# A recommendation tower on one core: the first two tables of the first macro looked up in f32, unsplit

### Which function is being tuned?

```python
# batch 2048; 27 tables: 10 of 1000 rows, 8 of 1250, 8 of 12500, 1 of 125000; 128 wide, f32
e = stack([tbl_f[ids[:, f]] for f in range(27)], axis=1)     # 2048 x 27 x 128
dot = einsum('bnd,bmd->bnm', e, e)                           # all pairs of features
z = dot.reshape(2048, 27 * 27)[:, idx]                       # the 351 pairs i < j
h = concatenate([z, dense_ctx], axis=1)                      # + 16 dense inputs
h = maximum(h @ W_top1 + b_top1, 0.0)                        # 367 -> 512
h = maximum(h @ W_top2 + b_top2, 0.0)                        # 512 -> 256
y = h @ W_top3
```

### What was edited?

The first pair of tables (`WHOLE` is 2 tables) is looked up in the first macro straight from the loaded f32 tables, with one f32 matmul for each chunk; it waits for the tables' arrival in place of their split. The two tables are rounded later by ScalarE, and VectorE makes their rests after the loop over the first five pairs; the second macro's lookup waits for them. The ids of four pairs are spread before the first lookup (two before). ScalarE's order of shifts and roundings is changed to fit, and tables 7 to 10 arrive in the places of tables 2, 3, 4 and 5 (before: 0, 1, 3 and 2).

```diff
-        PLACE = [0, 1, 2, 3, 4, 5, 6, 0, 1, 3, 2]
+        PLACE = [0, 1, 2, 3, 4, 5, 6, 2, 3, 4, 5]
...
+        WHOLE = GROUPS[0][1]
...
-                if m == 0:
-                    pe.wait_ge(lo_made, k + n)
+                if m == 0 and k < WHOLE:
+                    for i in range(n):
+                        pe.wait_ge(table_in[k + i], 32)
+                elif m == 0:
+                    pe.wait_ge(lo_made, k + n - WHOLE)
+                elif m == 1 and k < WHOLE:
+                    pe.wait_ge(first_lo_made, WHOLE)
...
+                            if m == 0 and k < WHOLE:
+                                last = nc.tensor.matmul(half, coming[k + i][:, c, :], seen.bitcast(f32),
+                                                        start=(c == 0 and i == 0), stop=(c == CHUNKS[k] - 1),
+                                                        skip_group_check=True)
+                                continue
...
-            spread_ids(0)
-            spread_ids(1)
-            for g in range(EARLY):
-                look_up(0, g)
-                spread_ids(g + 2)
+            for g in range(4):
+                spread_ids(g)
+            look_up(0, 0)
+            spread_ids(4)
+            look_up(0, 1)
+            spread_ids(5)
+            look_up(0, 2)
+            look_up(0, 3)
...
             shift_ids(0, 0)
-            round_table(0)
-            round_table(1)
             shift_ids(0, 1)
+            shift_ids(0, 2)
             round_table(2)
             round_table(3)
-            shift_ids(0, 2)
+            shift_ids(0, 3)
             round_table(4)
             round_table(5)
             copy_looked_up(0, 0)
-            shift_ids(0, 3)
+            round_table(0)
+            shift_ids(0, 4)
             round_table(6)
             round_table(7)
             copy_looked_up(0, 1)
-            shift_ids(0, 4)
+            round_table(1)
             round_table(8)
             copy_looked_up(0, 2)
             round_table(9)
...
-            for g in range(NGR - 1):
+            make_hot(0, 0)
+            for g in range(1, NGR - 1):
                 make_hot(0, g, 0, 2)
                 make_rest(2 * g)
                 make_rest(2 * g + 1)
                 make_hot(0, g, 2)
+            for k in range(WHOLE):
+                make_rest(k)
```

More of the change, by code:

```diff
@@ L181, in build @@
         table_in = [sem(f"table_in{k}") for k in range(NO)]
+        WHOLE = GROUPS[0][1]
+        first_hi_made, first_lo_made = sem("first_hi_made"), sem("first_lo_made")
         hi_made = sem("hi_made")
@@ L236, in load_table @@
                 if PLACE[k] in PLACE[:k]:
-                    sp.wait_ge(lo_made, PLACE.index(PLACE[k]) + 1)
+                    sp.wait_ge(lo_made, PLACE.index(PLACE[k]) - WHOLE + 1)
                 rows_of = tables[one_hot[k]].rearrange("(p c) d -> p c d", c=CHUNKS[k])
@@ L277, in _ @@
                 load_ids(1, g)
-            sp.wait_ge(lo_made, NO)
+            sp.wait_ge(lo_made, NO - WHOLE)
             load_weights()
@@ L547, in round_table @@
                 act.wait_ge(table_in[k], 32)
-                nc.scalar.copy(table_hi[k][0:ROWS_P, :, :], coming[k]).then_inc(hi_made, 1)
+                nc.scalar.copy(table_hi[k][0:ROWS_P, :, :], coming[k]
+                               ).then_inc(first_hi_made if k < WHOLE else hi_made, 1)
             def copy_turned(t, first=0, last=None):
@@ L700, in make_rest @@
             def make_rest(k):
-                dve.wait_ge(hi_made, k + 1)
+                if k < WHOLE:
+                    dve.wait_ge(first_hi_made, k + 1)
+                else:
+                    dve.wait_ge(hi_made, k - WHOLE + 1)
                 nc.vector.tensor_tensor(table_lo[k][0:ROWS_P, :, :], coming[k],
-                                        table_hi[k][0:ROWS_P, :, :].bitcast(f32), ALU.subtract).then_inc(lo_made, 1)
+                                        table_hi[k][0:ROWS_P, :, :].bitcast(f32), ALU.subtract
+                                        ).then_inc(first_lo_made if k < WHOLE else lo_made, 1)
             def make_hot(m, g, first=0, last=None):
```

### Where does the old version spend its time?

How to read it: one execution, slowest core, us unless ns; L and a number is a source line. 1 busy time by engine, 2 the same in 40 slices (tenths; PEclk the granted TensorE clock), 3 DMA queues, 4 the chain that set the end, 5 groups by cost and what they waited for, 6 DMA issues and landing times.

```text
span 360.9 us, 13652 instructions
## 1 busy us (share of the span) xinstructions
PE 348.7 (97%) x6180; PEld 312.8 (87%) x6180; DVE 241.5 (67%) x271; ACT 163.3 (45%) x345; POOL 256.3 (71%) x272
## 2 busy tenths in 40 slices
PE   4899999999999999999999999999999999998987
PEld 1778988999999999999899889999999899996876
DVE  4797997889087944989277962889548890971321
ACT  5478636463427444462535535282342734351402
POOL 6788777777777777777777777777777777777300
PEclk9999999999999999999999999999999999999999
DMA  7995448344232423344232522424332442222100
GB/s 208 257 264 133 109 104 224 82 113 118 53 84 82 119 70 81 85 113 112 58 84 57 143 70 53 114 82 119 84 81 55 121 95 53 55 58 56 34 4 1
DMA packets 17545, 35.08 MB, mean 97 GB/s; under 512 B 5778, under 2 KB 7067, under 8 KB 17488
## 3 DMA queue, kind: packets, MB, share of 16 engines
q0 software_dynamic: 8384, 17.19, 19.7%
q1 hardware_dynamic: 8560, 16.76, 17.5%
q10 hardware_dynamic: 544, 0.27, 0.3%
HBM read 34.19 MB, written 0.01 MB: 95 GB/s over the span
## 4 chain that ended last, share of the span: by engine, by line
PE 92%; DVE 5%; ACT 1%; issue 1%; DVEq 0%
PE look L362 25%; PE look L364 22%; PE prod L384 14%; PE mlp L397 11%; PE look L342 7%; PE mlp L403 7%; DVE table_lo L702 3%; PE look L463 2%; PE mlp L392 2%; DVE hot L715 1%; PE prod L333 1%; PE mlp L442 1%; ACT shifted L574 1%; PE look L403 1%; ACT emb L583 0%
## 5 line engine op out<-in xcount | busy, mean ns | idle before, releaser
L313 POOL DMA_INDIRECT rows<-in_tbl,index x262 | 255.3, 974 | 80.9 <-issue 78.3
L715 DVE TENSOR_SCALAR hot<-shifted 125x1056 fp32r<-125x1056 f32 (+3 forms) x185 | 195.6, 1104 | 79.1 <-PE look L364 70.5
L362 PE MATMUL look<-hot,table_hi 125*128 125x256 f32 x690 | 176.9, 295 | 4.0 <-DVE table_lo L702 3.4
L364 PE MATMUL look<-hot,table_lo 125*128 125x256 f32 x690 | 168.4, 282 | 0.0
L362 PEld LDWEIGHTS look<-hot,table_hi 125*128 125x128 f32 x690 | 131.0, 190 | 13.5 <-DVE table_lo L702 7.8
L364 PEld LDWEIGHTS look<-hot,table_lo 125*128 125x128 f32 x690 | 131.3, 190 | 0.2
L574 ACT ACTIVATE shifted<-id_rows,shifts 125x512 f32<-125x512 int32 (+1 forms) x78 | 50.8, 705 | 43.7 <-DVE hot L715 42.4
L583 ACT COPY emb<-look 128x256 f32<-128x256 f32 (+1 forms) x90 | 33.7, 463 | 70.3 <-PE look L364 47.9
L384 PEld LDWEIGHTS prod<-emb 128*26 128x26 f32 x4096 | 44.3, 103 | 13.6 <-issue 2.6
L384 PE MATMUL prod<-emb 128*26 128x26 f32 x4096 | 54.2, 191 | 1.2 <-issue 0.7
L397 PE MATMUL mlp<-feats_t,w_sb 128*128 128x256 f32 x168 | 39.0, 385 | 0.9 <-DVE feats_t L723 0.9
(11 more groups left out here) (52 smaller groups left out, 96.8 us busy)
## 6 DMA issues: line engine op xcount, KB each, us to landing
id_rows<-in_ids_t SPq DMA_DIRECT2D x35, 256.0 KB
rows<-in_tbl,index POOLq DMA_INDIRECT x262
emb<-in_tbl SPq DMA_DIRECT2D x5, 448.0 KB
byj<-in_tbl SPq DMA_DIRECT2D x2, 448.0 KB
w_sb<-in_tbl SPq DMA_DIRECT2D x2, 448.0 KB
emb<-in_tbl SPq DMA_DIRECT2D x1, 560.0 KB
id_rows<-in_ids_t SPq DMA_DIRECT2D x4, 128.0 KB
w_sb<-in_w SPq DMA_DIRECT2D x2, 256.0 KB
```

What stands on the lines that cost most here:

```text
L313: nc.gpsimd.indirect_dma_start(out=rows[r][:, i * DIM:(i + 1) * DIM], out_offset=None, in_=tables[order[first + i]], in_offset=bass.Indire ...
L362: nc.tensor.matmul(half, table_hi[k + i][0:ROWS_P, c, :], seen, start=(c == 0 and i == 0), stop=False, skip_group_check=True)
L364: last = nc.tensor.matmul(half, table_lo[k + i][0:ROWS_P, c, :], seen, start=False, stop=(c == CHUNKS[k] - 1), skip_group_check=True)
L715: nc.vector.tensor_scalar(hot[x % HOTS][0:ROWS_P, 0:pieces * PIECE].rearrange("p (a b) -> p a b", b=PIECE), shifted[use % 2][0:ROWS_P, 0:p ...
```

### What were the times without the change?

| what | value |
|---|---|
| time, median of 3 | 362.9 us |
| time of the profiled execution | 362.72 us |
| its span | 360.9 us |
| granted TensorE clock over the span | 1.00 |
| PE busy | 348.7 us (97%) |
| DVE busy | 241.5 us (67%) |
| ACT busy | 163.3 us (45%) |
| chain that ended last: PE | 92% |
| chain that ended last: DVE | 5% |

### What was expected?

TensorE and VectorE handing work to each other bound the first 40 us, then nearly all TensorE. +0.4 (pair) + 1.0 (late rounding) - 0.8 (slack) is +0.6 quick, about +3 slow; weighed about +1: 363.9 us, range 361.9 to 366.4.

### Did it help?

The kernel now needs 1.1% more time.

The changed kernel took 366.62 us (median of 6 runs, 364.46 to 369.42) beside 362.87 us for the kernel before on the same chip: a ratio of 1.0111, 95% interval 1.0065 to 1.0158. It is slower by about 4 us.

A forecast was written before the change was run, and what follows sets the result against it.

The forecast's parts named there:

- the term for the first pair of tables: Pair 0's lookup on TensorE: f32 ends at 16.1 us instead of 15.7 at the quick pace, +0.4 us.
- The start of the f32 lookup: Pair 0 on TensorE: no wait for rests but two more spreads ahead; start about 8.9 us, 1.2 us earlier.
- The price of the f32 lookup: Pair 0's 16 f32 matmuls at 0.45 us cost 7.2 us; 2 to 3 us later if the first third runs slow.
- The sums: Whole kernel: +0.6 us at TensorE's quick pace, about +3 us at the slow pace, weighed to about +1 us.
- The late rounding: ScalarE shifts pair 4's ids before rounding tables 6 and 7; the shift waits for pair 2's one-hots: +1.0 us.
- The two spreads missing later: Between later lookups: two spreads fewer give TensorE about 2 us it can't use while VectorE sets the period.
- The rests of tables 0 and 1: VectorE: 2.4 us of rests fall into its 2.87 us wait before table 10's rest; 0.8 us slack regained there.
- The way to the other side: Start of kernel: unbroken spreads bring the quick pace early, rounding isn't late; about 362.0 us; faster 0.22, same 0.28.

### Why was the prediction wrong?

The direction was right, slower; the forecast of 363.9 us (361.9 to 366.4) was too low beside 366.62 us. The step that failed is the term for the first pair of tables, which the sum put at +0.4 us at TensorE's quick pace: in the trace the pair ended 4.0 us later than before the change (19.75 us against 15.74).

The main cause of the loss is the slow pace of TensorE over the first 15 us, through the four spreads (f32 matmuls over 6 rows that spread the ids over the partitions) and the first 5 us of the f32 lookup, so that the f32 lookup took 9.7 us where the split one took 5.6, without starting earlier. This is shown: with the same spreads over 128 rows, 122 of them zeros, the f32 lookup took 6.9 us, the second pair started at 16.99 us in place of 20.80, and the kernel took 362.61 us, 0.9980 of the time before (0.9958 to 1.0003) in place of 1.0111. The same edit on the kernel before changed nothing (1.0002); there the granted clock was at 0.50 again by the time its split lookup began, after a wait of 3.35 us.

- **The start of the f32 lookup.** The prediction put it at 8.9 us, 1.2 us earlier than before. It was 10.03 us, 0.1 us earlier. The two spreads that were moved ahead cost 1.8 us each at the slow pace, where the prediction's start leaves 1.1 us for each; together they are about as long as the wait for the rests that they replaced (3.44 us). With the spreads and ScalarE's shifts put back the lookup did start early, at 8.72 us, and the kernel took 363.99 us, 1.0026 of the time before (0.9997 to 1.0056).
- **The price of the f32 lookup: the step that failed.** The prediction had 7.2 us at the quick pace and 2 to 3 us more if a third ran slow. The lookup took 9.72 us, 2.5 us above the quick price; with the 1.1 us of the late start this makes the 4.0 us in place of +0.4. Both prices were near (9.2 to 10.2 us slow; quick, 6.91 us with 128-row spreads); the weighing of the two was wrong. The sums, +0.6 us quick and +3 us slow, were weighed to about +1, which gives the slow pace about one chance in six, and no reason stands beside that weight. The prediction's way to a kernel that isn't slower says that unbroken spreads bring the quick pace early. They didn't: seven microseconds of 6-row spreads left the pace slow, until about 15 us. The sum for the slow case, about +3 us, was near the +3.75 us of the medians. The term lies on the path nearly one for one: with 8 of the 16 f32 matmuls left out the kernel took 363.53 us (ratio 1.0000, 0.9972 to 1.0028).
- **The late rounding.** The prediction had 1.0 us for ScalarE's shift of pair 4's ids ahead of the rounding of tables 6 and 7. The trace has VectorE waiting 0.71 us, but the order was worth more: with tables 6 and 7 rounded ahead of the shift the kernel took 364.83 us (1.0050, 1.0027 to 1.0074), about 2 us less than the change, with intervals that overlap a little. The mechanism was right and the size was not: TensorE's wait before the fourth pair was then 1.16 us in place of 1.96, and the granted clock stayed at 1.00 in all 12 runs, while the change itself showed a mean of 0.995 in 4 of 6, and its trace a fall to 0.50 for 3.4 us. An estimate of what that fall costs, from the trace of the change: 15 records 0.21 us apart in place of 0.12, or about 1.4 us. That this makes up the rest of the 2 us isn't shown. Nor does the cost add to that of the slow start: with the 128-row spreads VectorE still waited 0.58 us for the rounding and the clock fell in the trace, and the kernel lost nothing.
- **The two spreads missing later.** That TensorE couldn't use the freed 2 us while VectorE sets the period was right for one of them: the place became a wait, 1.96 us with the late rounding. The other came back: in the trace with the rounding in order the second pair started 4.1 us late and the first turns 3.0 us late. That the clock would fall after this wait wasn't in the prediction. Filling the idle time didn't prevent it: with two more 6-row matmuls in the wait the clock fell as before (367.3 us, ratio 1.0098, 1.0065 to 1.0131).
- **The rests of tables 0 and 1.** The prediction had them nearly absorbed by VectorE's wait of 2.87 us ahead of table 10's rest, if on time, and took 0.8 us back there. With the spreads and shifts put back they were absorbed, with 0.64 us of the wait left. In the changed kernel nothing was left and nothing came back: table 10's rest began 5.56 us late.
- **The way to the other side.** The prediction said that the quick pace, come early, and a rounding that isn't late would give about 362.0 us. With the 128-row spreads alone, the rounding still late, it was 362.61 us, so the first condition was the one that counts; the change as made doesn't meet it.

On the clock, the Trainium skill (TensorE: Matmul & The Clock Gate, Part 1) says that the slow state is the default and that activity releases it. The traces agree as to the start: before the change the f32r records are 0.21 us apart at first, as where the granted clock reads 0.50, and 0.12 us from 13.7 us on; after it, 3 or 4 f32 records lie in each microsecond until 15 us and 6 or 7 from there to 19 us. That part of the Trainium skill puts the release down to how busy the engine has been; here TensorE was busy from 2.92 us on and stayed slow until 15 us, so the measurement decides. On the f32 price, the Trainium skill (FP8 and Floating Point Precision, TensorE Precision Notes) says that a true f32 matmul makes four passes through the array; the traces agree nearly, 0.43 us for one f32 matmul (6.91 us by 16) beside 0.12 us for one f32r record, a factor of 3.6, where the split needs two records.

What stays open: how much of the loss the two moved spreads carry by themselves, with a split lookup behind them, wasn't tried; nor was the old order at the quick pace. What in the stretch before the fourth pair brings the clock down, and how much of the 2 us of the late rounding is that fall, isn't shown. The moment at which the pace rises also differs between traces of the same start (about 15 us with the change, about 16 us with the rounding first), and one trace of each kernel doesn't say how much of the spread between runs this makes.

### What carries over to other kernels?

Price work at the start of a kernel by the pace at which TensorE will run there, read from the spacing of the records and not from its busy share; an exchange that came out even with the quick pace early (6.9 us of f32 for 5.6 us of split work and a wait: 0.9980 of the time) lost 4 us at the slow one. Before filling a wait with work taken from later on, look at what that work was doing there: if it ran in a wait of its own, nothing is freed. When an order of issue is rearranged, follow each engine's queue past the edit, since one shift placed ahead of two roundings was worth about 2 us here.

### What did the hardware show that I had not expected?

- Busy was not quick here. Four f32 spreads of 6 rows kept TensorE busy from 2.92 to 10.03 us at the slow pace, about 1.8 us each. With 128 rows, mostly zeros, the pace rose during them: the eight records took 6.28 us in place of 7.18, and the f32 lookup behind them was quick throughout, 6.91 us in place of 9.72.
- Busy didn't hold the clock either: with 6-row matmuls from 30.03 to 32.01 us the granted clock still went to 0.50 after 32 us, as it did after an empty wait of 1.96 us (a mean of 0.995 in 7 of 11 runs and in 4 of 6). With a wait of 1.16 us it stayed at 1.00 in 12 of 12 runs.
- The clock column of the profile can be silent about the start. In the kernel before it reads 1.00 over the first 13 us, while the f32r records are 0.21 us apart, and in the changed one over the first 15 us, while the f32 lookup runs at its slow pace; in the kernel before with 128-row spreads it reads 0.62 and 0.52 from 10 to 14 us, with the same 0.21 us. The mean clock of a run therefore leaves that stretch out.
